# A two-layer graph network: packed experts, a split-precision convolution, and an addition moved from TensorE to DVE

### Which function is being tuned?

```python
# graph convolution (layer 0)
adj_norm = adj * d_inv_sqrt[:, None] * d_inv_sqrt[None, :]
out = relu((adj_norm @ x) @ W.T + b)

# causal attention (layer 1): 4 heads of width 64, 4 experts per head
q = einsum('bnsd,neod->bneso', sx, wq)
k = einsum('bnsd,nod->bnso', sx, wk)
v = einsum('bnsd,nod->bnso', sx, wv)
scores = einsum('bnesd,bntd->bnest', q, k) * d ** 0.5 + causal
qkv = einsum('bnest,bntd->bnesd', softmax(scores), v)
# then a gate over the 4 experts of each head, a residual, a layer norm
```

### What does the change do?

Block 0 of the attention takes two experts per unit, side by side in 512 columns, so that it has two units per pair of heads in place of four. In units of five steps or more, the groups with odd t above 1 have no fourth pass: one pass pair per unit (`spread`) makes the negated maxima for all rows in a PSUM slot, ACT copies it to `shift`, DVE adds `shift` to the scores and writes them to `pt`, and ACT takes the exponential in place. The sum over experts becomes two additions in place of a strided reduction. The weights of the attention are loaded during the stage before it. The multiplication by the last gate runs on DVE in place of POOL. In part two of the convolution both operands are split into a high and a low fp32r half (ACT makes the high ones, POOL and DVE the low ones), and three fp32r passes take the place of the fp32 product.

```diff
+    RH, AHEAD, FIRST_HALVES = 3, 2, 6
+    projected, token_of = 0, {}
+    for n, k, i in TURN:
+        if k >= 2 and projected < min(EARLY_TILES + SUB * n, 10 * (n + 1)):
+            token_of[i] = projected
+            projected += 1
...
+            m_sweep = Mem(nc, sweep)
+            rows = m_sweep.sb("gc_rows", [P, ROWS, NP])
+            cols = m_sweep.sb("gc_cols", [P, COLS, SWEEP])
+        xs_hi = m.sb("gc_xs_hi", [P, NT, DM], F32R)
+        r_hi = m.sb("gc_r_hi", [P, RH, 2, BLK], F32R)
+        r_lo = m.sb("gc_r_lo", [P, RH, 2, BLK], F32R)
+        xs_lo = m.sb("gc_xs_lo", [P, NT, DM], F32R)
...
+                pool.wait_ge(block_full, 4)
+                for t in range(NT):
+                    pool.wait_ge(x_hi_ready, t + 1)
+                    pool.tensor_tensor(xs_lo[:, t, :], xs[:, t, :], xs_hi[:, t, :].bitcast(F32),
+                                       ALU.subtract).then_inc(x_lo_ready, 1)
...
+                def tokens_high(t):
+                    act.activation(xs_hi[:, t, :], xs[:, t, :], ACT.Copy).then_inc(x_hi_ready, 1)
+
+                def ring_high(n, k, i):
+                    w = LATE[n][1]
+                    act.wait_ge(late_loaded[k], (n + 1) * 16)
+                    if i >= RH:
+                        act.wait_ge(late_used, i - RH + 1)
+                    act.activation(r_hi[:, i % RH, :, 0:w], ring[:, k, :, 0:w], ACT.Copy).then_inc(r_hi_ready, 1)
+
+                act.wait_ge(sum_v, NT)
+                act.wait_ge(sum_a, NT)
+                act.wait_ge(xs_ready, NT)
+                for t in range(FIRST_HALVES):
+                    tokens_high(t)
+                for i in range(RH):
+                    ring_high(*TURN[i])
...
+                halves = FIRST_HALVES
+                for n, k, i in TURN:
+                    for t in range(halves, min(halves + 2, NT)):
+                        tokens_high(t)
+                        halves += 1
+                    if k == 0 and n:
+                        evacuate(3 + n, LATE[n - 1][1])
+                    if i >= RH:
+                        ring_high(n, k, i)
+                evacuate(3 + len(LATE), LATE[-1][1])
...
-                        pe.wait_ge(late_loaded[k], (n + 1) * 16)
+                        i = n * PAIRS + k
+                        if n == 0:
+                            pe.wait_ge(x_lo_ready, 2 * k + 2)
+                        pe.wait_ge(r_lo_ready, i + 1)
                         for j in range(2):
+                            hi, lo = r_hi[:, i % RH, j, 0:w], r_lo[:, i % RH, j, 0:w]
                             for c in range(DC):
-                                ins = pe.matmul(acc[:, bank_of(4 + n), c, 0:w], xs[:, 2 * k + j, c * P:(c + 1) * P],
-                                                ring[:, k, j, 0:w], start=(k + j == 0), stop=(k == PAIRS - 1 and j == 1))
+                                x_hi = xs_hi[:, 2 * k + j, c * P:(c + 1) * P]
+                                x_lo = xs_lo[:, 2 * k + j, c * P:(c + 1) * P]
+                                to = acc[:, bank_of(4 + n), c, 0:w]
+                                pe.matmul(to, x_hi, lo, start=(k + j == 0), stop=False)
+                                pe.matmul(to, x_lo, hi, start=False, stop=False)
+                                ins = pe.matmul(to, x_hi, hi, start=False, stop=(k == PAIRS - 1 and j == 1))
                         ins.then_inc(late_used, 1)
-                        if k >= 2 and turned < min(EARLY_TILES + SUB * n, 10 * (n + 1)):
-                            project()
+                        if i in token_of:
+                            project(token_of[i])
...
+                def ring_low(n, k, i):
+                    w = LATE[n][1]
+                    dve.wait_ge(r_hi_ready, i + 1)
+                    if i >= RH:
+                        dve.wait_ge(late_used, i - RH + 1)
+                    dve.tensor_tensor(r_lo[:, i % RH, :, 0:w], ring[:, k, :, 0:w], r_hi[:, i % RH, :, 0:w].bitcast(F32),
+                                      ALU.subtract).then_inc(r_lo_ready, 1)
...
+                dve.wait_ge(block_full, 4)
+                for i in range(AHEAD):
+                    ring_low(*TURN[i])
+                for n, k, i in TURN:
+                    if i + AHEAD < len(TURN):
+                        ring_low(*TURN[i + AHEAD])
+                    if i in token_of:
+                        token(token_of[i])
+                for t in range(projected, NT + 2):
+                    token(t)
...
+                weights.load(sp, io)
...
+EXPERTS = [BLK // w for _, w in QBLOCKS]
+UNITS = [(hp, b, e) for hp in range(NPR) for b in range(NQB) for e in range(0, NE, EXPERTS[b])]
...
+def shifted_by_vector(g):
+
+    u, t, _, _ = GROUPS[g]
+    return spread_row(u) and t % 2 == 1 and t > 1
+
+
+def spread_row(u):
+
+    return steps_of(u) >= 5
+
+
+SHIFTED = [g for g in range(FIRST[NU]) if shifted_by_vector(g)]
+SHIFTED_UPTO = {g: i for i, g in enumerate(SHIFTED)}
...
+            if k == steps_of(u) - 1 and u + 1 in SPREAD:
+                out.append(("spread", u + 1))
...
+                    for x in range(EXPERTS[b]):
+                        ins = pe.matmul(psX[:, x * bw:(x + 1) * bw], wq_sb[:, e + x, :], sxT[:, hp, c0:c0 + bw],
+                                        start=True, stop=True)
+                    ins.then_inc(x_full, 1)
...
+                    by_vector = g in SHIFTED_UPTO
+                    for left, right, n in ((klo, qhi, 0), (khi, qlo, 1), (khi, qhi, 2)):
                         for l in range(2):
-                            pe.matmul(psR[:, slot, l, 0:w], left[lanes[l], kc:kc + P],
-                                      right[lanes[l], u % 3, off:off + w], start=first, stop=False)
+                            ins = pe.matmul(packed(psR[:, slot, l, 0:w], g), left[lanes[l], kc:kc + P],
+                                            columns(right[lanes[l], u % 3, :], g), start=n == 0,
+                                            stop=n == 2 and by_vector and not diag)
+                    if not by_vector:
+                        for l in range(2):
+                            ins = pe.matmul(packed(psR[:, slot, l, 0:w], g), ones_r[lanes[l], :],
+                                            columns(nm[lanes[l], u % 2, :], g), start=False, stop=not diag)
+                    if diag:
+                        for x in range(0, w, w // EXPERTS[b]):
+                            for h in range(2):
+                                for l in range(2):
+                                    ins = pe.matmul(psR[:, slot, l, x:x + P], isel[lanes[l], h, :],
+                                                    hide_col[lanes[l], h, :], start=False,
+                                                    stop=h == 1 and x + w // EXPERTS[b] == w)
+                    ins.then_inc(s_full, 1)
+
...
+                def spread(u):
+                    pe.wait_ge(x_read, turn_of["r", u] + 1)
+                    slot = take_slot(pe, ("spread", u))
                     for l in range(2):
+                        ins = pe.matmul(psR[:, slot, l, :], ones_r[lanes[l], :], nm[lanes[l], u % 2, :], start=True, stop=True)
+                    ins.then_inc(b_full, 1)
...
                     u, t, off, w = GROUPS[g]
+                    if g in SHIFTED_UPTO:
+                        act.wait_ge(taken, SHIFTED_UPTO[g] + 1)
+                        act.activation(pt[:, g % PTS, :, 0:w], pt[:, g % PTS, :, 0:w], ACT.Exp).then_inc(e_ready, 1)
+                        return
                     act.wait_ge(s_full, g + 1)
...
+                def spread(u):
+                    i = SPREAD.index(u)
+                    act.wait_ge(b_full, i + 1)
+                    if i:
+                        act.wait_ge(taken, sum(1 for g in SHIFTED if g < FIRST[u]))
+                    act.activation(shift[:, :, :], psR[:, slot_of["spread", u] % SLOTS, :, :], ACT.Copy).then_inc(b_ready, 1)
 
...
+                def take_shifted(g):
+                    u, t, off, w = GROUPS[g]
+                    dve.wait_ge(s_full, g + 1)
+                    dve.wait_ge(b_ready, SPREAD.index(u) + 1)
+                    dve.wait_ge(pv_done, g - PTS + 1)
+                    dve.wait_ge(added, g - PTS + 1)
+                    dve.tensor_tensor(pt[:, g % PTS, :, 0:w], psR[:, slot_of["score", g] % SLOTS, :, 0:w],
+                                      shift[:, :, off:off + w], ALU.add).then_inc(taken, 1)
+
...
-                        link(dve.tensor_reduce(mixed[:, 0:ws, :], on[:, 0:ws, :, :].rearrange("p s e c -> p s c e"),
-                                               AX.X, ALU.add))
+                        link(dve.tensor_tensor(on[:, 0:ws, 0:2, :], on[:, 0:ws, 0:2, :], on[:, 0:ws, 2:4, :], ALU.add))
+                        link(dve.tensor_tensor(on[:, 0:ws, 0, :], on[:, 0:ws, 0, :], on[:, 0:ws, 1, :], ALU.add))
                         hsl = hn[:, c0 // P:c0 // P + ws, hp * P:(hp + 1) * P]
```

(75 more changed lines are left out.)

112 lines of the change are left out of this document (62 added, 50 removed).

### Where does the old version spend its time?

The page is one execution under the profiler, slowest core; times in us unless marked ns, Lnnn a source line. Parts: engine busy times, 40 slices in busy tenths (PEclk is TensorE's granted clock), DMA queues, the critical chain, the costliest instruction groups (busy, mean ns, idle before and its releaser), DMA issues. The chain is left out here.

```text
span 3405.0 us, 46074 instructions
## 1 busy us (share of the span) xinstructions
PE 3050.7 (90%) x18110; PEld 1843.3 (54%) x18110; DVE 1807.9 (53%) x2823; ACT 1245.1 (37%) x1663; POOL 1749.1 (51%) x940
## 2 busy tenths in 40 slices
PE   7999897679997889999999999788999999999953
PEld 3446566468885555555555555455555555555532
DVE  4522764487733455565555640145556555565566
ACT  2210220355634234444444444223434444444433
POOL 0000020233320356778888899536687879888014
PEclk9999888889997899999999999789999999999976
DMA  9961100299960000000000000000000000000001
GB/s 392 424 219 53 62 1 0 94 290 279 268 122 21 1 1 1 1 1 1 1 1 1 1 1 1 1 1 1 1 1 1 1 1 1 1 1 1 1 4 39
DMA packets 63605, 195.23 MB, mean 57 GB/s; under 512 B 8227, under 2 KB 24993, under 8 KB 53410
## 3 DMA queue, kind: packets, MB, share of 16 engines
q1 hardware_dynamic: 38642, 147.98, 11.2%
q0 software_dynamic: 24752, 44.31, 7.2%
HBM read 188.86 MB, written 3.41 MB: 56 GB/s over the span
## 5 line engine op out<-in xcount | busy, mean ns | idle before, releaser
L1913 POOL TENSOR_TENSOR at_acc<-at_acc,at_pt 128x1024 f32<-128x1024 f32 (+3 forms) x678 | 1445.6, 2132 | 256.7 <-ACT at_pt L1735 180.4
L1795 DVE TENSOR_REDUCE at_mx<-at_psR 128x2 f32<-128x1024 f32 (+3 forms) x784 | 860.3, 1113 | 837.5 <-PE at_psR L1626 518.2
L1735 ACT ACTIVATE at_pt<-at_psR 128x1024 f32<-128x1024 f32 (+3 forms) x784 | 730.4, 936 | 946.4 <-PE at_psR L1647 596.9
L1663 PE MATMUL at_psO<-at_pt,v 128*64 128x512 f32 (+3 forms) x3136 | 703.5, 570 | 11.6 <-DVE at_oT L1814 10.6
L1626 PE MATMUL at_psR<-at_khi,at_qhi 64*128 64x512 f32 (+3 forms) x1568 | 343.1, 432 | 40.0 <-ACT at_pt L1735 11.7
L1644 PE MATMUL at_psR<-at_qhi,at_klo 64*128 64x512 f32 (+3 forms) x1568 | 344.8, 435 | 34.9 <-DVE at_mx L1795 26.2
L1663 PEld LDWEIGHTS at_psO<-at_pt,v 128*64 128x64 f32 x3136 | 194.4, 139 | 329.8 <-issue 273.5
L1250 PE MATMUL ga_acc<-h,ga_ring 128*128 128x257 f32 (+1 forms) x1352 | 306.0, 386 | 28.5 <-ACT ga_ring L1144 24.9
L1644 PEld LDWEIGHTS at_psR<-at_qhi,at_klo 64*128 64x128 f32 x1568 | 151.4, 188 | 292.6 <-issue 268.9
L1644 PE MATMUL at_psR<-at_qlo,at_khi 64*128 64x512 f32 (+3 forms) x1568 | 299.1, 376 | 0.0
L1644 PE MATMUL at_psR<-at_qhi,at_khi 64*128 64x512 f32 (+3 forms) x1568 | 298.4, 375 | 0.0
(11 more groups left out here) (320 smaller groups left out, 3298.1 us busy)
## 6 DMA issues: line engine op xcount, KB each, us to landing
gc_rows<-in_adj SPq DMA_DIRECT2D x26, 1664.0 KB, 16.8
ga_rows<-in_adj SPq DMA_DIRECT2D x26, 1664.0 KB, 9.8
ga_ring<-in_adjT POOLq DMA_DIRECT2D x78, 512.0 KB, 23.7
gc_cols<-in_adjT SPq DMA_DIRECT2D x26, 1024.0 KB, 14.0
gc_ring<-in_adjT SPq DMA_DIRECT2D x26, 512.0 KB, 7.1
gc_ring<-in_adjT SPq DMA_DIRECT2D x13, 256.0 KB, 2.8
ga_ring<-in_adjT POOLq DMA_DIRECT2D x13, 256.0 KB, 9.4
out_x<-X SPq DMA_DIRECT2D x6, 512.0 KB
```

What stands on the lines that cost most here:

```text
L1663: ins = pe.matmul(psO[lanes[l], off:off + w], v1[:, t, (2 * hp + l) * D:(2 * hp + l + 1) * D], pt[:, g % PTS, l, 0:w], start=g == FIRST[u] ...
L1735: act.activation(pt[:, g % PTS, :, 0:w], psR[:, slot_of["score", g] % SLOTS, :, 0:w], ACT.Exp).then_inc(e_ready, 1)
L1795: dve.tensor_reduce(mx[:, u % 2, :, s, c:c + 1].rearrange("p l o -> p (l o)"), psR[:, slot_of["max", i] % SLOTS, :, 0:w], AX.X, ALU.max).t ...
L1913: pool.tensor_tensor(to, to, got, ALU.add).then_inc(added, 1)
```

### How fast was the old version?

| | |
|---|---|
| median of three runs | 3412.46 us (3399.31 to 3412.57) |
| profiled execution, its own time | 3406.7 us |
| its span | 3405.0 us |
| TensorE matmul (PE) busy | 3050.7 us, 90% |
| DVE busy | 1807.9 us, 53% |
| POOL busy | 1749.1 us, 51% |
| ACT busy | 1245.1 us, 37% |
| mean granted TensorE clock | 0.941 of full speed |

### What did the forecast say?

TensorE was taken to bound both changed places (busy 293 of 300 us in long attention units). Convolution 16, block 0 30, weights and last gate 10, fourth pass 15 sum to 71 us, giving 3341 us; 3285 to 3380 us for 8 in 10.

### Faster or slower?

New time over old: 1.0101, so slower.

The changed kernel takes 3445.35 us (median of four runs, 3443.52 to 3448.99). That is 1% slower: its time divided by that of the kernel before (3410.22 us, median of the four runs taken with it) is 1.0101, with a 95% interval of 1.0086 to 1.0115. Some 35 us are lost where 71 us were forecast to be gained.

The account below looks back on a forecast made before the run.

Parts of the forecast that it names:

- 15 us of a nominal 65: Long attention units: dropping the fourth pass from some 320 groups gains 15 us net, not 65, mostly in masked or narrow steps.
- The step that failed: Shifted groups: DVE takes on some 400 us but is half idle; 40 spread passes give back 9 us.
- 16 us net: Convolution, part two: three fp32r passes per product save 21 us, some 8 us given back at new blocks.
- 15 each: Block 0: half as many units save about 15 us in each pair of heads, 30 us in all.
- The early weights: Loading the attention weights early saves the wait of 8.2 us for the gate matrix.
- The last gate: End of the attention: the changed last gate saves about 2 us.
- The stated way to a slower time: Full-height fp32r pass at twice the estimate, DVE delaying slots 0.3 us in 320 steps: about 3440 us.

### Why was the prediction wrong?

**The cause.** Two parts of the change lose 72 us together, and the rest wins 39 us. The two are the addition moved from TensorE to DVE (the shift) and the sum over experts as two additions on DVE in place of one strided reduction. With both taken back, the kernel took 3373.07 us, against some 3411 us before and 3445.35 us with all of the change. From there the new sum alone costs 37 us (3410.35 us) and the shift alone 50 us (3423.5 us).

**The removed pass was said to be worth little, and that held.** The fourth score pass, 0.23 us, is gone from 320 groups. The prediction gave this 15 us of a nominal 65, because the second maximum of a step takes the PSUM slot of the first score and so waits for that score's exponential. With the pass left out and nothing put in its place, the kernel took 3372.15 us against 3373.07 us with the pass: the 74 us of work turned into a wait of TensorE for exponentials of 70.1 us in 225 places. With the second maximum moved behind the first value product, leaving the same pass out took the kernel from 3409.69 to 3349.91 us. So the pass is free because the second maximum stands right behind the second score and waits there for the exponential; where it stands does matter, while the slots are taken in the same order in all four kernels. Even the 15 us were too many: masked and narrow steps gave next to nothing, the last two units 4 to 5 us.

**The step that failed: the price of the shift.** The prediction put DVE's added work, some 400 us, at nothing, as DVE "is half idle", and the 40 passes that spread the maxima at 9 us. That DVE had time was true for the steady steps, which kept their lengths to 0.03 us with 1.2 us more of DVE in each. But a spread pass takes 0.43 us to the next start and not 0.23 us, and in 17 of the 40 units TensorE waits some 0.2 us before it. It makes the first step 0.4 to 0.7 us longer: 24.6 us in 38 units, for the 9 us. And the shift puts DVE between an odd score and its exponential. So where DVE works on a gate and POOL is behind, the exponentials come later: 15.2 us in the gate steps of eight blocks, and some 2 us in the fourth step of the units that follow (5.1 us with the stretches at a clock of 0.50 that fall there). These steps hold some 41 us net, after 4.0 us won in the last two units. The kernel with the shift alone was 50 us slower than the one without, where a gain of 15 us was forecast; where the other 9 us arise is open. No run has the spread passes without DVE's additions: the split between them is read from the steps of one trace each.

**The step that was missing: the sum over experts.** The prediction has no term for it. Two additions of 1024 and 512 elements look cheaper than a strided reduction of 2048 that takes 3.62 to 3.86 us, since alone they take 1.23 and 0.69 us. But POOL runs sum after sum at that point, and each DVE addition with two SBUF operands takes as long as it takes POOL to end the sum it is in: 3.37, 2.74 and, for the residual addition behind them, 2.71 us. DVE reads no maximum for 10.7 us, where it was 7.2 us before. TensorE's wait for these maxima grew from 26.2 to 56.7 us in ten places, and was 61.9 us with no shift in the kernel. Part of what shift and sum lose comes through the clock: in blocks 2 to 5 TensorE worked at a granted clock of 0.50 for 47.8 us, where it had been 24.8 us, which by estimate is some 12 us of time. The reduction, with one operand, was held up by 0.2 us at most. The Trainium skill has this in "SBUF — State Buffer", section "Who interferes with whom": a DVE instruction with two SBUF inputs contends with a GpSimd instruction that reads SBUF, while on this chip a reduction never does. The trace agrees with the first (3.37 us beside POOL, 1.23 us alone) and nearly with the second (3.81 us in the median, 3.62 us alone), and the shift, whose one input is in PSUM, kept its 1.21 us in the median.

**The convolution: right mechanism, too large a size.** An fp32r pass of full height takes 0.23 us, as was estimated from a pair of half height (231.40, 231.62, 231.86 us in the changed kernel), and 0.69 us per product replace 0.89 us. The forecast was 16 us net, and 8.7 us came in this trace, 8.6 to 11.8 us over seven kernels with this code. PE was busy for 124.01 of 136 us in this part, where it had been 141.19 of 144. The part starts 3.4 us later. At the two hand-overs to a new block it is 4.4 and 3.4 us from one product to the next, where a product takes 0.7 us, and the clock is 0.50 for 3.4 us behind each. The first fp32r product after each fp32 projection takes 0.89 us.

**Block 0 and the weights.** Half as many units saved 10.9 and 22.8 us, where 15 each were forecast; in the kernel with neither the shift nor the new sum, block 1 gave 5 us of that back. The early weights show no gain where 8 us were forecast: from the end of the convolution to the first attention matmul it was 738.5 us before and 735.1 to 741.3 us in seven kernels with them. The wait of 8.2 us for the gate matrix is gone, and a wait of 5.8 us for POOL's masks stands there. The last gate took 1.8 us less, as forecast (2 us), but from the last unit's output to the end of the kernel it was 158.3 us before and 158.4 us after.

**The stated way to a slower time** was an fp32r pass at twice its price together with a delay of 0.3 us in each of 320 steps. Neither took place. Its price was also summed too low: the delay alone makes 96 us, which gives the stated 3440 us, and the dearer passes would add some 70 us. The time did end on that side, by a stall in few steps and not by a little in each.

### What carries over to other kernels?

Before a pass is taken from the busiest engine, follow the buffers through one step: where the next user of a slot waits for a fixed chain (here score, exponential, slot), a shorter instruction inside that chain's shadow is worth nothing, and the profile calls the engine busy all the same. Work moved to an engine with idle time is paid for at the places where that engine is late, so look at its worst step and not at its mean. Beside a busy POOL, count a DVE operation with two SBUF operands as one POOL operation long (here 2.7 to 3.4 us in place of 0.7 to 1.2 us); a strided reduction of twice the length can be the cheaper one.

### What did the runs show that was not expected?

- The change from fp32r matmuls to fp32 and back costs about 0.2 us: an fp32r pair of 512 columns takes 0.23 us to the next start between fp32r pairs, 0.31 us when an fp32 product follows, 0.33 us when it is the first behind one, and 0.43 us when both hold. In the convolution the first fp32r product after an fp32 one takes 0.89 us and those after it 0.69 us.
- Waits that the records hide: with matmuls recorded at 0.40 us that follow each other every 0.23 us, a wait of 0.24 us shows no idle time at all. It is seen only between starts.
- POOL's sums suffer from the same meeting. Beside DVE's additions five of them took 13.66 us, 2.73 us each, where one takes 2.37 us.
